# A two-set hand-over of row tiles in the output and value tiles, roots on VectorE, and a scratch in operand order, in a two-layer transformer kernel

## The edit

Five things are changed together. In the output and value tiles the four banks are two sets, one bank of each row tile in a set; each part works on the first set (3 pairs of matmuls) and then the second, and signals and waits are per set. The planner no longer prefers attention work inside these tiles, and VectorE takes the first set's banks 0.69 us earlier in its plan. In layer 1 the inverse root of the variance is made on VectorE from the bit pattern with three Newton steps, without ScalarE's square root. The columns of the q and k weights (and biases) are permuted in the packing, so that the scratch has the row order of the operands, and it is read in four transfers, not six. Costs and spacing constants of the planner are new, and with them the order of steps (some constants are left out here).

```diff
-Q_PARTS, K_PARTS = (0, 1, 0), (0, 0, 1)
+Q_PIECES, K_PIECES = ((0, 2), (2, 1)), ((1, 2), (0, 1))
...
-EARLY = 2.213
-LATE = 8.0
-LOAD_AHEAD = 25
+EARLY = 3.368
+LATE = 8.865
+LOAD_AHEAD = 29.489
...
-O_AT = 10.5
+O_AT = 10.925
...
-VISIT_SPAN = 0.9
-T_LATER = 1.08
-PV_AT = 0.37
-BETWEEN, BESIDE = 2.0, 0.0
-S_APART, T_APART = 2.0, 1.5
-LN_AT = (0.3, 0.3, 0.6, 0.6)
+VISIT_SPAN = 0.928
+T_LATER = 0.567
+PV_AT = 0.356
+BETWEEN = 2.298
+S_APART, T_APART = 1.795, 1.518
+LN_AT = (0.18, 0.32, 0.6, 0.74)
...
+        if l:
+            end["stats", l, b, "x"] = end["ln_scratch"] = place("dve", stats, "newton", l, b)
+            return
...
+    def banks_in_order(ns):
+
+        return [(ns[t], i, 2 * i + t) for t in range(2) for i in range(2)]
...
-            for n in ns:
-                for i in range(2):
-                    done = end["v", l, b] = place("dve", max(e, used, end["bv"]), "vsum", 2 * n + i,
-                                                  l, b, 2 * ns.index(n) + i)
+            for n, i, tt in banks_in_order(ns):
+                made = e - (HALF_TILE if n == ns[0] else 0.0)
+                done = end["v", l, b] = place("dve", max(made, used, end["bv"]), "vsum", 2 * n + i, l, b, tt)
                 free_pair(n, done)
...
-        lead = BETWEEN if unfinished else -BESIDE
+        lead = BETWEEN if unfinished and state["whole"] else 0.0
...
-        seen[(what, octet % 2)] = seen.get((what, octet % 2), 0) + 6 * 16
+        seen[(what, octet % 2)] = seen.get((what, octet % 2), 0) + 4 * 16
...
-                    to = qk_scratch[n] if what == "q" or l else k_scratch[b]
                     sp.wait_ge(g_freed, n_g_free[qk_g[n]])
+                    if what == "q" or l:
+                        to = qk_scratch[n].rearrange("s two d p t -> (two d p) s t")
+                    else:
+                        to = k_scratch[:, :, :, b, :].rearrange("s g d t -> (g d) s t")
                     sp.dma_start(to, qk_parts[:, n % 2, :, :].bitcast(F32)).then_inc(qk_out[n % 2], 16)
                 elif kind == "qkin":
                     _, n, what, l, b, octet = s
                     sp.wait_ge(qk_out[n % 2], 16 * (n // 2 + 1))
-                    dst, parts, here = (q_op, Q_PARTS, q_here) if what == "q" else (k_op, K_PARTS, k_here)
+                    dst, pieces, here = (q_op, Q_PIECES, q_here) if what == "q" else (k_op, K_PIECES, k_here)
                     if octet >= 2:
                         sp.wait_ge(t_made, t_count(2 * octet - 3))
-                    heads = qk_scratch[n].rearrange("(p two d) s t -> two s d p t", two=2, d=HD)
                     for half in range(2):
-                        for g, part in enumerate(parts):
+                        for g, parts in pieces:
                             rows = ROW_TILE * half + g * HD
-                            sp.dma_start(dst[rows:rows + HD, octet % 2, :, :].bitcast(F32), heads[half, part]
-                                         ).then_inc(here[octet % 2], 16)
+                            sp.dma_start(dst[rows:rows + parts * HD, octet % 2, :, :].bitcast(F32),
+                                         qk_scratch[n, 0:parts, half]).then_inc(here[octet % 2], 16)
...
+            def inverse_root_from_bits(dst, value):
+
+                link(dve.tensor_scalar(dst.bitcast(I32), value.bitcast(I32), -0.5, ROOT_SEED, ALU.mult, ALU.add))
+                for step in range(3):
+                    link(dve.scalar_tensor_tensor(out=newton[:, :], in0=dst, scalar=-0.5, in1=dst,
+                                                  op0=ALU.mult, op1=ALU.mult))
+                    link(dve.tensor_tensor(newton[:, :], newton[:, :], value, ALU.mult))
+                    last = dve.scalar_tensor_tensor(out=dst, in0=newton[:, :], scalar=1.5, in1=dst,
+                                                    op0=ALU.add, op1=ALU.mult)
+                    if step < 2:
+                        link(last)
+                return last
...
-                    banks = [bank_of(2 * ns[tt // 2] + tt % 2) for tt in range(TT)]
+                    banks = [bank_of(2 * ns[tt % 2] + tt // 2) for tt in range(TT)]
                     if kind == "v1":
                         slot, k = s[4:]
                         first, final = k == 0, k == KT - 1
                     else:
                         hs, first, final = s[4:]
                     if part == 1:
-                        pe.wait_ge(turned_over, turn[ns])
+                        pe.wait_ge(turned_over, turn[ns] - 1)
                     else:
                         if first:
-                            for n in ns:
-                                wait_pair(n)
+                            wait_pair(ns[0])
                             over[ns] = 0
                         pe.wait_ge(split_done, n_split[c])
                         if kind == "out":
                             pe.wait_ge(hlo_done, n_hlo[hs])
                         else:
                             pe.wait_ge(g_freed, x_free_count[s])
-                    steps_of = [(t, m) for t in range(2) for m in range(3)]
-
-                    def operands_at(rows, i):
-                        t, m = steps_of[i]
+
+                    def operands_at(rows, t, m):
                         tt = 2 * rows + t
                         a, b = splits[m]
                         at = slice(tt * P, (tt + 1) * P)
@@ -1458,11 +1505,19 @@
                                 first and part == 0 and m == 0, final and part == 1 and m == 2)
 
                     here = over[ns]
-                    last = two_tiles(len(steps_of), lambda i: operands_at(here, i),
-                                     lambda i: operands_at(1 - here, i), True)
+                    last = two_tiles(3, lambda m: operands_at(here, 0, m), lambda m: operands_at(1 - here, 0, m), True)
+                    if part == 0:
+                        last.then_inc(turned_over, 1)
+                        if first:
+                            wait_pair(ns[1])
+                    else:
+                        if group_ends(s):
+                            last.then_inc(work_done, 1)
+                        pe.wait_ge(turned_over, turn[ns])
+                    last = two_tiles(3, lambda m: operands_at(here, 1, m), lambda m: operands_at(1 - here, 1, m), True)
                     if part == 0:
                         over[ns] = 1 - here
-                        halves[0] += 1
+                        halves[0] += 2
                         turn[ns] = halves[0]
                         last.then_inc(turned_over, 1)
...
+def by_rows(w):
+
+    return w.reshape(-1, 4, 4, 2, HD).transpose(0, 1, 3, 4, 2).reshape(w.shape)
...
-    qk_scratch = nc.dram_tensor("qk_scratch", (26, P, 2, T), F32).ap()
-    k_scratch = nc.dram_tensor("k_scratch", (B, P, 2, T), F32).ap()
+    qk_scratch = nc.dram_tensor("qk_scratch", (26, 2, 2, HD, 4, T), F32).ap()
+    k_scratch = nc.dram_tensor("k_scratch", (2, G, HD, B, T), F32).ap()
```

More of the change, by code:

```diff
@@ L8 @@
 F32R = mybir.dt.float32r
+I32 = mybir.dt.int32
 BF16 = mybir.dt.bfloat16
@@ L35 @@
 LOWEST = -3.0e38
+ROOT_SEED = float(0x5F3759DF)
 def score_blocks(job):
@@ L81, in chunk_table @@
     return {n: i for i, n in enumerate(names)}
-PE_US = {"xtr": 0.75, "proj": 2.76, "vtr": 1.2, "v1": 1.38, "out": 1.38, "S": 0.25, "T": 0.25, "PV": 2.8, "busy": 2.5}
+PE_US = {'xtr': 0.75, 'proj': 2.76, 'vtr': 0.982, 'v1': 1.414, 'out': 1.353, 'S': 0.25, 'T': 0.252, 'PV': 2.8, 'busy': 2.5}
 ACT_US = {"whi": 0.53, "root": 1.6, "root2": 1.6, "xhi": 0.55, "qhi": 0.59,
           "tanh": 0.5, "exp": 0.92, "oev": 0.5, "hhi": 0.53, "oout": 0.45}
-DVE_US = {"stats": 3.2, "rstd": 1.1, "ms": 0.6, "rstd2": 1.2, "xn": 0.55, "xlo": 0.7, "qres": 0.68,
+DVE_US = {"stats": 3.2, "rstd": 1.1, "ms": 0.6, "rstd2": 1.2, "newton": 2.1, "xn": 0.55, "xlo": 0.7, "qres": 0.68,
           "vsum": 0.62, "vev": 0.62, "gsum": 0.61, "hmul": 0.61, "xadd": 0.62, "smax": 0.67, "mrow": 0.6,
           "recip": 0.45, "norm": 0.75, "hlo": 0.7}
-POOL_US = {"wlo": 1.27, "xbias": 1.25, "mask": 0.42}
+POOL_US = {'wlo': 1.27, 'xbias': 1.125, 'mask': 0.425}
 SP_US = {"wload": 0.43, "losave": 0.4, "loback": 0.4, "qkout": 0.4, "qkin": 2.5, "kin": 2.5, "mout": 0.8, "min": 0.8,
@@ L96 @@
 SIGNAL = {"pe": 0.22, "act": 0.16, "dve": 0.15, "pool": 0.1, "sp": 0.1}
[L97 to L100, removed]
+TRANSFER = 3.865
+HALF_TILE = 0.69
+QK_WRITE, QK_READ = 5.889, 8.0
+O_WRITE, O_READ = 3.872, 6.995
+R_WRITE, R_READ = 4.0, 4.847
 BIAS_READ = 8.0
-BIAS_APART = 8.0
-EARLY = 2.213
-LATE = 8.0
-LOAD_AHEAD = 25
+BIAS_APART = 9.804
+EARLY = 3.368
+LATE = 8.865
+LOAD_AHEAD = 29.489
 TAIL = 37.724
-O_AT = 10.5
+O_AT = 10.925
 QK_AT = 0
-VISIT_SPAN = 0.9
-T_LATER = 1.08
-PV_AT = 0.37
-BETWEEN, BESIDE = 2.0, 0.0
-S_APART, T_APART = 2.0, 1.5
-LN_AT = (0.3, 0.3, 0.6, 0.6)
+VISIT_SPAN = 0.928
[4 more added lines that the diff above has]
+LN_AT = (0.18, 0.32, 0.6, 0.74)
 X_AT = (12.0, 18.351)
-Q_AT = 2.5
-OCTET_AT = (13.3, 15.8, 17.8, 18.45, 21.5, 23.8, 25.8, 27.8)
+Q_AT = 2.206
```

(83 more changed lines are left out.)

## The program it belongs to

```python
def _L0_attn_ref(x, Wq, Wkv, Wo, bo):        # causal, 32 heads of 16, 8 key/value groups
    q = jnp.dot(x, Wq).reshape(b, t, H, HD).transpose(0, 2, 1, 3)
    kv = jnp.dot(x, Wkv).reshape(b, t, G, 2, HD).transpose(2, 3, 0, 1, 4)
...
def _L0_ffn_ref(x, ln_w, gate_w, up_w, down_w):
    nx = x * jax.lax.rsqrt(var + RMS_EPS) * ln_w
...
    return jnp.einsum('bsi,hi->bsh', jax.nn.silu(g) * u, down_w)
...
x = L0_attn_x                                # (2, 512, 512), float32
xn = _layernorm(x, axis=-1)
x = x + _L0_attn_ref(xn, ...) + _L0_ffn_ref(xn, ...)   # FF 1792
xn = _layernorm(x, axis=-1)
x = x + _L1_attn_ref(xn, ...) + _L1_ffn_ref(xn, ...)   # FF 1376, attention with biases, 32 key heads
```

## Baseline

| what | before |
|---|---|
| time, median of 3 runs | 800.47 us |
| profiled execution, span | 798.4 us |
| PE busy | 767.7 us (96%), 7030 matmuls |
| DVE, ACT, POOL busy | 499.1, 396.2, 404.7 us |
| chain that ended last | PE 78%, DMA 7%, DVE 4%, SP's queue 4%, ACT 3% |
| PE's longest waits | h_lo 3.3 us, causal 3.1 us (at the start), p before a T visit 2.9 us, k_op from qk_scratch 1.4 us |
| q_op from qk_scratch | 96 transfers of 128 KB each, 4.4 us to landing |

### One profiled run, no edit

How to read it: one execution, slowest core, us unless ns; L and a number is a source line. 1 busy time by engine, 2 the same in 40 slices (tenths; PEclk the granted TensorE clock), 3 DMA queues, 4 the chain that set the end, 5 groups by cost and what they waited for, 6 DMA issues and landing times.

```text
span 798.4 us, 18576 instructions
## 1 busy us (share of the span) xinstructions
PE 767.7 (96%) x7030; PEld 579.3 (73%) x7030; DVE 499.1 (63%) x1536; ACT 396.2 (50%) x595; POOL 404.7 (51%) x548
## 2 busy tenths in 40 slices
PE   8989999999999998998999999999999999999997
PEld 4767888776788876686776777678667777677674
DVE  7647866667676687655564769656475857474223
ACT  2444355466545456444564546454455545545431
POOL 4434454555655454464364545445478635555631
PEclk9999999999999999998999999999999999999999
DMA  6647247372646372654848384647758584843331
GB/s 227 196 132 202 75 147 157 107 172 83 142 124 144 110 158 95 128 175 89 195 113 192 112 176 153 130 132 155 196 147 215 116 207 149 151 137 97 94 107 53
DMA packets 71784, 113.49 MB, mean 142 GB/s; under 512 B 21128, under 2 KB 21128, under 8 KB 71688
## 3 DMA queue, kind: packets, MB, share of 16 engines
q1 hardware_dynamic: 67088, 103.92, 51.8%
q10 hardware_dynamic: 4608, 8.39, 2.9%
HBM read 86.78 MB, written 25.43 MB: 141 GB/s over the span
## 4 chain that ended last, share of the span: by engine, by line
PE 78%; DMA 7%; DVE 4%; SPq 4%; ACT 3%; issue 2%; POOL 0%; ACTq 0%; DVEq 0%; POOLq 0%
PE pair L1375 61%; PE pair L1517 6%; PE pair L1501 5%; PE pair L1483 5%; SPq L959 3%; DMA w_raw<-weights_in 3%; DMA k_op<-qk_scratch 2%; DVE pair L1318 2%; DMA o_scratch<-o_t 1%; PE pair L1387 1%; ACT p L1094 1%; PE pair L1394 1%; DVE gate L1280 1%; DMA context<-o_scratch 1%; DVE xt_lo L1246 0%
## 5 line engine op out<-in xcount | busy, mean ns | idle before, releaser
L1058 POOL TENSOR_TENSOR w_lo<-w_raw,w_hi 128x512 fp32r<-128x512 f32 x201 | 264.5, 1328 | 119.9 <-ACT w_hi L1101 113.4
L1318 DVE CUSTOM_DVE_ANT_0 pair<-pair,causal 128x128 f32<-128x128 f32 (+3 forms) x512 | 236.8, 521 | 77.2 <-PE pair L1483 77.0
L1081 POOL TENSOR_SCALAR_AFFINE_SELECT p<-p 128x256 f32<-128x256 f32 (+1 forms) x320 | 117.0, 389 | 257.1 <-ACT p L1094 256.6
L1094 ACT ACTIVATE p<-pair 128x1024 f32<-128x1024 f32 x160 | 164.2, 1026 | 150.1 <-PE pair L1501 141.1
L1375 PE MATMUL pair<-xt_hi,w_hi 64*128 64x512 f32 x1024 | 207.9, 397 | 7.0 <-DVE h L1289 3.3
L1375 PE MATMUL pair<-xt_lo,w_hi 64*128 64x512 f32 x1024 | 203.7, 388 | 0.0
L1375 PE MATMUL pair<-xt_hi,w_lo 64*128 64x512 f32 x1024 | 203.6, 388 | 0.0
L1101 ACT ACTIVATE w_hi<-w_raw 128x512 fp32r<-128x512 f32 x201 | 119.3, 626 | 37.4 <-PE pair L1375 19.4
L1375 PEld LDWEIGHTS pair<-xt_hi,w_hi 64*128 64x128 f32 x1024 | 99.4, 185 | 31.1 <-DVE h L1289 4.2
L1375 PEld LDWEIGHTS pair<-xt_hi,w_lo 64*128 64x128 f32 x1024 | 99.4, 184 | 18.5
L1375 PE MATMUL pair<-w_hi,h_hi 64*128 64x512 f32 x528 | 109.3, 410 | 3.4 <-issue 1.2
(11 more groups left out here) (78 smaller groups left out, 637.6 us busy)
## 6 DMA issues: line engine op xcount, KB each, us to landing
w_raw<-weights_in SPq DMA_DIRECT2D x201, 256.0 KB, 3.3
qk_scratch<-qk_parts SPq DMA_DIRECT2D x24, 512.0 KB, 3.4
q_op<-qk_scratch SPq DMA_DIRECT2D x96, 128.0 KB, 4.4
o_scratch<-o_t ACTq DMA_DIRECT2D x32, 256.0 KB, 3.6
k_op<-qk_scratch SPq DMA_DIRECT2D x48, 128.0 KB, 6.8
context<-o_scratch SPq DMA_DIRECT2D x16, 256.0 KB
inverse<-r_scratch SPq DMA_DIRECT2D x16, 256.0 KB
k_op<-k_scratch SPq DMA_DIRECT2D x48, 64.0 KB, 4.8
```

Of the source, the lines that this page charges most:

```text
L1058: pool.tensor_tensor(w_lo[:, c % SPLIT, :], w_raw[:, c % RAW, :], w_hi[:, c % SPLIT, :].bitcast(F32), ALU.subtract).then_inc(split_done, 1)
L1081: pool.affine_select(out=view, in_=view, compare_op=ALU.is_ge, fill=0.0, base=0, pattern=[[0, n], [1, P]] if n == 2 else [[1, P]], channel ...
L1094: act.activation(p32[:, j % PRING:j % PRING + 2, :], pairs[slot_of[n]][:, :, :], ACT.Exp, scale=SCALE).then_inc(exp_done, 1)
L1318: last = dve.tensor_tensor_reduce(out=bank[:, at:at + n], in0=bank[:, at:at + n], in1=causal[:, 512 - n:], scale=1.0, scalar=LOWEST, op0=A ...
```

## A guess before measuring

The prediction took TensorE as the bound, busy in 767.7 of 798.4 us. It summed 800.5 - 8.1 (bare swaps) - 0.7 (end) - 2 (order, shorter reads) = 789.7 us, and predicted 789.5 us, range 782 to 797.

## Measured

Change in run time: +21.3%.

The changed kernel takes 969.44 us (median of 4 runs, 967.78 to 972.45) beside 799.52 us for the kernel before; the ratio is 1.213, with a 95% interval of 1.2076 to 1.2184. It is slower by 170 us.

The account below looks back on a forecast made before the run.

Parts of the forecast that it names:

- worth some of 1 to 3 us: TensorE's idle from many small waits: new order and shorter scratch reads may win 1 to 3 us, or lose as much.
- The chance of 6% for slower: Whole kernel: chance 0.06 of ending slower by over 0.5%, beside 0.81 for faster and 0.13 for within 0.5%.
- the 806 us given for it: Strongest slower case: attention work placed before its inputs are ready; 10.7 us of idle grow by 14, swaps and end return 8.8.
- Each swap of the row tiles inside an output tile: Tiles of 24 matmuls: a bare swap costs 0.31 us (3.09 against 2.78 us); two sets should already meet the wait.
- About 26 of these swaps stand bare: Output and value tiles: 40% of 66 tiles have no attention work in the swap; 26 x 0.31 = 8.1 us won.
- 0.7 us at the end: End of the kernel: the first two banks are added into x three pairs earlier, winning 0.7 us.
- 2 us for the new order and all the rest: TensorE's small waits: new order and shorter reads counted as 2 us won, little of it on scratch reads (1.4 us).

## Review

### Why the prediction was wrong

**The main cause.** 128 of the 192 reads of q and k were merged into 64 whose source begins with a dimension of 2, and such a transfer runs on two of the 16 DMA engines: the packets under 512 B fell by 1920, as they do if each of the 64 leaves 2 and not 16 and 64 reads drop out, and with the whole core waiting for one the DMA share was 0.14. TensorE then waits 116.4 us on k_op, where it waited 1.4 us before. Put back into two reads of 16 rows each, with nothing else touched, the kernel took 776.14 us and not 969.44; with reads merged just as far but beginning with 32 rows it took 772.54 us; the new scratch layout with its merged reads, put alone into the kernel of before, took it from 799.94 to 991.58 us.

**The step that failed.** The prediction counted the scratch reads by their wait of before, 1.4 us, and took four reads for a shorter form of six, worth some of 1 to 3 us. The waits of before tell what a read costs as it is, not what it costs once its shape is another. The diff held the answer: `qk_scratch[n, 0:parts, half]` has the shape 2 x 16 x 4 x 512, and the merged read of k_scratch 2 x 16 x 2 x 512, where each read of before began with 16. The chance of 6% for slower, and the 806 us given for it, rested on the order of the steps; that wasn't what happened. With only the merged reads undone, the new order runs at 776.14 us, so it didn't cost time but won some.

**How two engines become 193 us.** An octet of layer 1 has four merged reads of 256 KB, together 1.05 MB. At the 54 to 59 GB/s that flow while all else stands still they need, by this estimate, 18 to 19 us, and the trace has 23 to 25 us from the last issue to the start of the scores. The weight tiles issued after them come late as well: ScalarE waits 110.5 us for w_raw, where it waited 17.8 us before and 10.4 us once the merged reads are undone. That they queue behind the reads on the two loaded engines fits, but isn't shown. Against the kernel in which only the merged reads are undone, the span grows by 192.7 us (966.4 - 773.7). TensorE's idle time, span less busy, accounts for 155.9 us of it (178.5 against 22.6), and its busy time for 36.8 us (787.9 against 751.1). The busy time grows because the granted clock is still at its lower level of 1.2 GHz when TensorE starts again after a hole: behind one of them pairs of matmuls start 0.43 us apart and not 0.23, and the mean granted clock is 0.907 in place of 0.999. In the changed kernel the granted clock is 0.50 in 16 stretches, 177.5 us in all, in which TensorE is still busy for 74.5 us. At 0.23 us a pair in place of 0.43 the work of these 74.5 us would take 35 us less, an estimate that covers nearly all of the 36.8 us.

**What the prediction had right, and what it sized wrong.**
- Each swap of the row tiles inside an output tile drains the array and costs 0.31 us; with two sets the wait is met in time. Right: where no attention work stands between, a tile of 12 pairs takes 2.72 us in place of 3.09.
- About 26 of these swaps stand bare, worth 8.1 us. Right in size: putting the drain back, in the new order and with the merged reads undone, cost 9.1 us by the ratios (7.9 us by the medians). How many of the swaps stand bare in that order wasn't counted.
- 0.7 us at the end, from the first banks being added earlier. With the merged reads undone the last matmul ends 4.7 us before the span does (769.0 of 773.7), before the change 5.4 us (793.0 of 798.4): 0.7 us.
- 2 us for the new order and all the rest. Sized too small: with the merged reads undone the kernel gains 23.8 us (799.94 - 776.14), and less 9.1 and 0.7 this leaves 14 us for order, roots and layout together. Two parts of it can be read in the traces. TensorE's idle time fell by 8.1 us (30.7 to 22.6) in all, the 0.7 us at the end among them. And the kernel before lost time to the clock, which the prediction gave no term: in these stretches (us; busy us of PE, PEld, DVE, ACT, POOL; PEclk, DMA share, GB/s) it was granted 0.66 and 0.83 of the clock, while with the merged reads undone the clock stands at 1.00 in the same windows, and the mean over the whole execution rose from 0.993 to 0.999.

```profile
45.00:50.00 5.00, 4.62 (x26) 3.63 (x26) 4.89 (x14) 2.00 (x7) 0.51 (x1) 0.66 0.51 182
360.00:370.00 10.00, 7.93 (x69) 4.89 (x63) 5.78 (x14) 4.19 (x5) 3.78 (x8) 0.83 0.26 84
370.00:380.00 10.00, 10.00 (x86) 8.01 (x86) 5.01 (x24) 4.36 (x6) 4.35 (x6) 0.83 0.70 105
```

The share that was not granted comes to 0.34 x 5 + 0.17 x 20 = 5.1 us, and as TensorE idled for a part of it, up to 5 us are won by the clock staying up (an estimate). How the 14 us divide among order, roots and layout wasn't tried.

So the prediction read the hand-over on TensorE well and passed over the part of the change that acts on another resource. Two terms of the sum held, one was too small by some 12 us, and the one that decided wasn't in it.

### What to carry to other kernels

When transfers are merged, look at the outermost dimension of both sides before counting transfers: keep it at 16 or a multiple, by laying the rows out in a line, or leave the reads apart; 16 and 32 were fast here, 2 cost 193 us. The Trainium skill has this as a rule for authors ("Put a dim whose size is a multiple of 16 (ideally the 128 partitions) outermost", DMA: Bandwidth & Descriptors, Rules for kernel authors), and the runs here agree: 969.44 us without it, 776.14 and 772.54 us with it. In this profile such transfers showed as a low DMA share (0.14) while everything waited for one, and as two small packets for each in place of 16. And a wait that costs little today says nothing about what it costs in a new shape.

### What the runs showed of the hardware

- In a hole with the DMA share at 0.14 the merged reads moved 54 GB/s, which is 27 GB/s each if it was two engines. Reads of the same size that begin with 32 rows landed in 4.7 us (q) and 7.1 us (k, medians), and in two windows of 3 us with them in flight the DMA share was 0.96 and 1.04.
- A stall costs twice: besides 155.9 us of added idle time, with half the clock after the holes, the same 7030 matmuls kept TensorE busy for 36.8 us more, nearly all of it through the 74.5 us that it was busy at a granted clock of 0.50 (estimated at 35 us).
- Two row tiles that accumulate into each other's banks swapped without a gap in the starts (0.22 to 0.23 us apart) with three pairs of matmuls, 0.69 us, between a set's end and its next use; draining at each swap cost 9.1 us over the kernel (7.9 by the medians).
- One execution of a program that otherwise takes 784 us took 1501.98 us. In its trace TensorE is busy for 1489.6 us, and its matmuls of 512 columns last 669 to 681 ns on the mean, near the 0.66 us at the lower clock behind a hole, while VectorE, ScalarE and GpSimd are busy about as long as ever (512.9, 393.8 and 396.8 us). Its page has no row of the granted clock, so whether the clock stayed at the lower level, and why, isn't shown.
